# Context spectrum: one matmul a table over stacked high and low rows, in place of three

## The edit

The nonzero rows of a phase's tables are gathered: 39 for the even phase, 38 for the odd. For each phase they are stacked three times along the contraction (high, low, high), as 117 and 114 partitions, and the context rows are stacked in the same order (high, high, low). One matmul a table then sums what three did. The stacked tables are built in the setup, with four small transfers inside SBUF; the stacked context rows come from DRAM with six transfers a sample (every second row) where there were two. TensorE waits for the stacked tables once, at the start of stage A.

```diff
+ZPH = [len(range(ph, CTX, 2)) for ph in range(2)]
...
+            for ph in range(2):
+                sp.dma_start(fz_lo[:, ph, :], T["dft_z"][ph:ph + 2 * ZPH[0] - 1:2, ph * 2 * P:(ph + 1) * 2 * P])\
+                  .then_inc(s_fraw, 16)
...
+            sp.wait_ge(s_flo, 1)
+            for ph, n in enumerate(ZPH):
+                sp.dma_start(fz[n:2 * n, ph, :].bitcast(F32), fz_lo[0:n, ph, :]).then_inc(s_fz, 16)
+                sp.dma_start(fz[2 * n:3 * n, ph, :].bitcast(F32), fz[0:n, ph, :].bitcast(F32)).then_inc(s_fz, 16)
             sp.wait_ge(s_mm, ZT)
             m_w1.load(sp)
...
-        zn = [sb(f"zn{h}", [CTX, D], F32R) for h in "hl"]
+        zn = sb("zn", [P, 2, D], F32R)
...
+            def load_zn(at):
+                for ph, n in enumerate(ZPH):
+                    for k, src in enumerate((zhi, zhi, zlo)):
+                        sp.dma_start(zn[k * n:(k + 1) * n, ph, :].bitcast(F32), src[at, :][ph:CTX:2, :]).then_inc(s_zn, 16)
...
                     sp.wait_ge(s_z, 2 * b + 2)
-                    for h, src in ((0, zhi), (1, zlo)):
-                        sp.dma_start(zn[h][:, :].bitcast(F32), src[bass.ds((b + 1) * CTX, CTX), :]).then_inc(s_zn, 16)
+                    load_zn(bass.ds((b + 1) * CTX, CTX))
...
                 cut = slice(half * DH, (half + 1) * DH)
-                for n in range(4):
-                    m = slice(n * P, (n + 1) * P)
-                    last = product(pe, ffn.side[n // 2][:, (n % 2) * DH:(n % 2 + 1) * DH],
-                                   [(fz[0][0:CTX, 0, m], fz[1][0:CTX, 0, m], zn[0][:, cut], zn[1][:, cut])])
+                for ph in range(2):
+                    r = 3 * ZPH[ph]
+                    for c in range(2):
+                        last = pe.matmul(ffn.side[ph][:, c * DH:(c + 1) * DH], fz[0:r, ph, c * P:(c + 1) * P],
+                                         zn[0:r, ph, cut], start=True, stop=True, skip_group_check=True)
                 last.then_inc(s_z, 1)
...
+            pe.wait_ge(s_fz, 64)
```

More of the change, by code:

```diff
@@ L240, in halves, with setup @@
         return [t.rearrange("p (k n) -> p k n", k=k) for t in (self.split[:, hi], self.split[:, lo], self.raw[:, lo])]
-def setup(nc, T, weights, spectra, tables, b1, zhi, zlo, gpad, const, s_g2, X0, s_x0,
+def setup(nc, T, weights, spectra, tables, fz, s_fz, b1, zhi, zlo, gpad, const, s_g2, X0, s_x0,
           b_cols, s_bcols, ln0, ln1, s_xn, bias_dram, s_bst):
@@ L264, in setup @@
         dft = Place(nc, ctx, "set_dft", 2 * P).halves(0, 1, P)
-        fz, inv = stage_a_tables(tables)
+        inv = stage_a_tables(tables)
         w1, w2 = ffn_weights(weights)
@@ L274, in setup @@
         m_dft = Halves(nc, sem, "dft_g", T["dft_g"], *dft)
-        m_fz = Halves(nc, sem, "dft_z", T["dft_z"], *fz)
+        fz_lo = sb("dft_z_lo", [ZPH[0], 2, 2 * P])
+        s_fraw, s_fhi, s_flo = sem("dft_z_loaded"), sem("dft_z_hi_done"), sem("dft_z_lo_done")
         m_inv = Halves(nc, sem, "dft_inv", T["dft_inv"], *inv)
@@ L365, in _ @@
             sp.dma_start(bp2[:, :], bcast(T["bp2"])).then_inc(s_bp2, 16)
-            for m in (m_dft, m_fz, m_inv):
-                m.load(sp)
+            m_dft.load(sp)
+            for ph in range(2):
+                sp.dma_start(fz_lo[:, ph, :], T["dft_z"][ph:ph + 2 * ZPH[0] - 1:2, ph * 2 * P:(ph + 1) * 2 * P])\
+                  .then_inc(s_fraw, 16)
+            m_inv.load(sp)
             sp.dma_start(g1c[:, :], T["g1"]).then_inc(s_cols, 16)
@@ L474, in _ @@
                 m_wp2.split_hi(act, k)
-            for m in (m_dft, m_fz, m_inv):
-                m.split_hi(act, 0)
+            m_dft.split_hi(act, 0)
+            act.wait_ge(s_fraw, 32)
+            nc.scalar.activation(fz[0:ZPH[0], :, :], fz_lo[:, :, :], ACT.Copy).then_inc(s_fhi, 1)
+            m_inv.split_hi(act, 0)
             for n in range(ZT):
@@ L577, in _ @@
                     m_wp2.split_lo(dve, n)
-                elif n < KH + 3:
-                    (m_dft, m_fz, m_inv)[n - KH].split_lo(dve, 0)
+                elif n == KH:
+                    m_dft.split_lo(dve, 0)
+                elif n == KH + 1:
+                    dve.wait_ge(s_fhi, 1)
+                    nc.vector.tensor_tensor(fz_lo[:, :, :], fz_lo[:, :, :], fz[0:ZPH[0], :, :].bitcast(F32),
+                                            ALU.subtract).then_inc(s_flo, 1)
+                elif n == KH + 2:
+                    m_inv.split_lo(dve, 0)
                 if n == KH + 3:
@@ L787, in stage_a_tables, with stage_a @@
 def stage_a_tables(tables):
-    return tables.halves(0, 1, 4 * P), tables.halves(8 * P, 1, 4 * P)
-def stage_a(nc, T, weights, spectra, tables, b1, s_g2, X0, s_x0, X1, s_ys, zhi, zlo, y_dram, ident, const,
+    return tables.halves(0, 1, 4 * P)
+def stage_a(nc, T, weights, spectra, tables, fz, s_fz, b1, s_g2, X0, s_x0, X1, s_ys, zhi, zlo, y_dram, ident, const,
             next_w1, s_y0, ln0, ln1, s_xn, bias_dram, s_bst, b_bias, s_bias_b):
@@ L848, in _ @@
             sp.dma_start(b2[:, :], bcast(T["b1b"])).then_inc(s_vec, 16)
-            sp.dma_start(zn[0][:, :].bitcast(F32), zhi[0:CTX, :]).then_inc(s_zn, 16)
-            sp.dma_start(zn[1][:, :].bitcast(F32), zlo[0:CTX, :]).then_inc(s_zn, 16)
+            def load_zn(at):
+                for ph, n in enumerate(ZPH):
+                    for k, src in enumerate((zhi, zhi, zlo)):
+                        sp.dma_start(zn[k * n:(k + 1) * n, ph, :].bitcast(F32), src[at, :][ph:CTX:2, :]).then_inc(s_zn, 16)
+            load_zn(slice(0, CTX))
             sp.wait_ge(s_bst[1], 32)
@@ L1064, in z_spectrum @@
                 if half == 0:
-                    pe.wait_ge(s_zn, 32 * b + 32)
+                    pe.wait_ge(s_zn, 96 * b + 96)
                     pe.wait_ge(s_y, NT * b + NT)
@@ L1814, in asb @@
                 return actx.enter_context(nc.sbuf_tensor(n, shape, dt))
-            tables = Place(nc, actx, "tables", 4 * 4 * P)
+            tables = Place(nc, actx, "tables", 2 * 4 * P)
+            fz, s_fz = asb("dft_z", [P, 2, 2 * P], F32R), sem("dft_z_stacked")
             b1 = asb("a_b1", [P, NF])
@@ L1821, in program @@
             s_xn = sem("x_normalised")
-            setup(nc, T, weights, spectra, tables, b1, zhi, zlo, gpad, const, s_g2, X[0], s_x0,
+            setup(nc, T, weights, spectra, tables, fz, s_fz, b1, zhi, zlo, gpad, const, s_g2, X[0], s_x0,
                   b_cols, s_cols, ln0, ln1, s_xn, bias_dram, s_bst)
-            stage_a(nc, T, weights, spectra, tables, b1, s_g2, X[0], s_x0, X[1], s_ys, zhi, zlo, y_dram,
+            stage_a(nc, T, weights, spectra, tables, fz, s_fz, b1, s_g2, X[0], s_x0, X[1], s_ys, zhi, zlo, y_dram,
                     ident[:, :], const, b_w1, s_y0, ln0, ln1, s_xn, bias_dram, s_bst, b_bias, s_bias_b)
```

## The program it belongs to

```python
# x: 16 samples x 512 tokens x 512; ctx: 16 samples x 77 rows x 512; L = 1024
def xattn(z, x, ...):                                   # z = ctx, x = layernorm(x)
    zn = layernorm(z @ W_in + b_in, g_ln, beta_ln)      # 16 x 77 x 512
    fz = rfft(zn, n=2*L, axis=1)                        # the context spectrum
    h = silu(pe @ Wp1 + bp1) @ Wp2 + bp2
    wfh = rfft(window[:, None] * h, n=2*L, axis=0)
    cwhz = irfft(wfh[None] * fz, n=2*L, axis=1)[:, :L]  # a causal convolution
    y = ffn(x, g1, be1, W1a, b1a, W1b, b1b) * cwhz[:, idx]   # idx: every second row
    return ffn(y, g2, be2, W2a, b2a, W2b, b2b)
x = x + xattn(ctx, layernorm(x), ...)
x = x + mixture_of_depths_ffn(layernorm(x), ...)        # top half of the tokens
```

## Baseline

| what | number |
|---|---|
| time, median of 3 runs | 2630.96 us (2629.39 to 2633.1) |
| span of the profiled execution, first to last instruction | 2633.3 us |
| mean granted TensorE clock over the span | 0.977 |
| PE busy | 2490.3 us, 95%, 11026 matmuls |
| VectorE, ScalarE, GpSimd busy | 1528.1 (58%), 972.2 (37%), 709.7 us (27%) |
| 203 to 1030 us, inside stage A (827 us) | PE busy 795.2, VectorE 677.8, ScalarE 372.3 us |
| 147 to 1030 us: PE waiting for GpSimd's `a_prl` before `inverse` | 34.1 us in 15 waits, longest 2.3 us |
| one spectrum matmul on record (77 x 256 moving) | 278 to 288 ns, with ends that overlap |

### Its profile

One profiled execution on the slowest core, in us unless ns is written; L12 is line 12 of the kernel. 1 busy time (PEld: TensorE's weight loads), 2 busy tenths in 40 slices (PEclk: granted clock), 3 DMA queues, 4 the chain that ended last, 5 costly groups with the idle time before them and its releaser, 6 DMA issues. The chain is left out here.

```text
span 2633.3 us, 31900 instructions
## 1 busy us (share of the span) xinstructions
PE 2490.3 (95%) x11026; PEld 2000.3 (76%) x11026; DVE 1528.1 (58%) x2641; ACT 972.2 (37%) x1668; POOL 709.7 (27%) x732
## 2 busy tenths in 40 slices
PE   6889999999999999799999999999899999999996
PEld 4467777777777777578777777787678888888885
DVE  6567788888788887556666666666542222222222
ACT  4544444544434444333333333333342222222221
POOL 4233233333323332224434433443011100110111
PEclk8899999999999999899999999999899999999998
DMA  4721111111111100512222222223203321331233
GB/s 175 237 54 37 53 57 37 37 37 37 37 37 71 39 37 17 207 49 81 95 84 100 84 83 96 80 80 112 101 32 128 112 85 59 127 112 34 110 111 113
DMA packets 103085, 215.24 MB, mean 82 GB/s; under 512 B 9997, under 2 KB 10253, under 8 KB 102648
## 3 DMA queue, kind: packets, MB, share of 16 engines
q1 hardware_dynamic: 92792, 180.99, 19.5%
q0 software_dynamic: 10240, 33.56, 3.6%
HBM read 128.39 MB, written 82.99 MB: 80 GB/s over the span
## 5 line engine op out<-in xcount | busy, mean ns | idle before, releaser
L755 DVE TENSOR_TENSOR cf_hidl<-cf_up,cf_hidh 128x512 fp32r<-128x512 f32 x128 | 88.5, 691 | 510.6 <-ACT cf_hidh L744 510.6
L726 PE MATMUL bf_acc<-weights,bf_hidh 128*128 128x512 f32 x1024 | 346.2, 399 | 1.2 <-DVE weights L181 1.2
L726 PE MATMUL af_acc<-weights,af_hidh 128*128 128x512 f32 x1024 | 345.6, 398 | 0.0
L216 PE MATMUL af_up<-af_xTh,weights 128*128 128x512 f32 x1024 | 323.4, 397 | 1.5 <-DVE af_xTl L769 1.5
L216 PE MATMUL bf_up<-bf_xTh,spectra 128*128 128x512 f32 x1024 | 322.8, 396 | 1.5 <-issue 1.5
L888 POOL TENSOR_TENSOR a_prl<-a_ta,a_prh 128x512 fp32r<-128x512 f32 x96 | 146.1, 1522 | 473.5 <-ACT a_prh L941 473.5
L1001 DVE TENSOR_TENSOR a_tb<-spectra_raw,a_zs 128x512 f32<-128x512 f32 x288 | 260.2, 930 | 3.3
L216 PEld LDWEIGHTS bf_up<-bf_xTh,spectra 128*128 128x128 f32 x1024 | 192.8, 188 | 49.1 <-issue 1.8
L726 PEld LDWEIGHTS bf_acc<-weights,bf_hidh 128*128 128x128 f32 x1024 | 192.4, 188 | 46.2 <-DVE weights L181 1.4
L726 PEld LDWEIGHTS af_acc<-weights,af_hidh 128*128 128x128 f32 x1024 | 192.8, 188 | 45.5
L216 PEld LDWEIGHTS af_up<-af_xTh,weights 128*128 128x128 f32 x1024 | 191.1, 189 | 45.3 <-issue 1.9
(11 more groups left out here) (185 smaller groups left out, 4439.0 us busy)
## 6 DMA issues: line engine op xcount, KB each, us to landing
tokens<-in_x SPq DMA_DIRECT2D x16, 1024.0 KB, 5.5
y_mid<-tokens SPq DMA_DIRECT2D x16, 1024.0 KB, 4.3
tokens<-y_mid SPq DMA_DIRECT2D x16, 1024.0 KB, 7.6
b_x<-in_x SPq DMA_DIRECT2D x16, 1024.0 KB, 5.3
u_mid<-rk_u SPq DMA_DIRECT2D x16, 1024.0 KB, 4.3
tokens<-rows_by_rank SPq DMA_DIRECT2D x16, 512.0 KB, 6.4
rk_u<-u_mid SPq DMA_DIRECT2D x8, 1024.0 KB, 7.7
spectra_raw<-u_mid SPq DMA_DIRECT2D x8, 1024.0 KB, 13.0
```

Source lines behind the costliest of these rows:

```text
L216: last = pe.matmul(out, a, b, start=(n == 0), stop=(n == len(pairs) - 1))
L726: last = pe.matmul(self.acc[t][:, :], a, b, start=(f == 0 and n == 0), stop=(f == self.nf - 1 and n == 2), skip_group_check=True)
L755: self.nc.vector.tensor_tensor(self.hid[1][:, f % 2, :], self.up[f % 2][:, :], self.hid[0][:, f % 2, :].bitcast(F32), ALU.subtract)\
```

## Measured

Change in run time: +0.41%.

The changed kernel takes 2642.22 us (median of 4 runs, 2641.49 to 2645.21) where the kernel before, run beside it, takes 2630.43 us (2629.39 to 2633.1): a ratio of 1.0041, with a 95% interval of 1.0029 to 1.0053. It is slower by about 12 us, though TensorE has less to do. The profiled execution of the changed kernel took 2642.69 us, its span is 2640.9 us.

A forecast was written before the change was run, and what follows sets the result against it. Stage A was held bound by the chain ending in GpSimd's low halves, not TensorE; at most 3 us gained, against 1.6 us for each added slow restart, gave 2630 us, between 2622 and 2644 us.

The forecast's parts named there:

- The removed work: TensorE's spectrum blocks in stage A: 8 of 12 matmuls go, 0.95 us from each of 32 blocks, 30 us in all.
- What of it reaches the end: End of a stage A sample: the chain starts at most about 0.2 us sooner, so 16 x 0.2 = 3 us can be gained.
- The first link: ScalarE's spectrum copy, which starts the chain to the inverse: at most about 0.2 us sooner, since ScalarE is busy until 617.28.
- the rest becomes waiting before the transposes and the inverse: TensorE in stage A: the other 1.7 us saved per sample become more waiting before the transposes and the inverse.
- Half-clock restarts: TensorE at the inverse: about a third of restarts are slow; more idling can add a few, and two more eat the gain.
- The price: A sample whose inverse restarts at the half clock: 59.11 us to the next inverse against 57.53 us, 1.6 us each.
- The slower side as it was put: Inverse restarts: over 3 us of idling makes all half-clock, some ten more samples lose 1.6 us, near 2644 us; slower 0.25.
- the chain between the copy and the inverse: Stage A: spectrum copy, VectorE groups and split, ending in GpSimd's low halves, for which TensorE waits 2.27 us before the inverse.
- The setup's four transfers and the six loads a sample: Transfers in the setup and stage A: said to lie beside work that is longer, with no time charged for them.

## Review

### Why the prediction was wrong

The main cause of the measured 12 us: TensorE, done 0.95 us sooner in each of 32 blocks, finished little sooner, waited instead, and came back from that wait at the half clock in 11 of 14 traced samples where it had been 6 (8.4 us); and VectorE, freed of a wait by the same speed, met a small step of GpSimd that is on the path (5.3 us in the same samples). The setup adds 3 us, and the shorter chain gives some 8 us back. With TensorE kept busy by needless matmuls before the inverse and VectorE held 0.4 us for GpSimd, the same change took 2615.74 us, 14 us less than the kernel before beside it (ratio 0.9945, interval 0.9929 to 0.9962); without the hold it took 2634.65 us (ratio 1.0006), and as it stands 2642.22 us (ratio 1.0041).

Not all of the 14 us is the change's. The same needless matmuls took the kernel before from 2631.68 to 2622.14 us; with them on both sides the change loses 12.5 us without the hold and gains some 4.6 us with it (14.1 against 9.5 us, each below the kernel before beside it). And the parts do not add up by the timed executions: with short blocks alone (the low products left out) the kernel took 2634.01 us, 2.3 us more than before (interval -0.5 to 5.0), with the new transfers alone 3.6 us more (0 to 5.3), together 5.9 of the 12 us. Where the rest comes from no run shows. The two need not be independent: with four transfers moved within the setup, the small step was slow in 13 of 15 samples in place of 5.

- **The removed work.** A spectrum block on TensorE was to fall from 1.42 us by 0.95 us; it fell to 0.47 us. Right.
- **What of it reaches the end.** At most 0.2 us a sample was expected, from ScalarE's copy starting sooner. The copy gained 0.24 us; with 0.22 us from the statistics and 0.08 us behind them, an undisturbed sample is 0.55 us shorter (56.98 against 57.53 us). The first link was read rightly; the gain was larger, about 8 us in 15 samples in place of 3 us, because the statistics were on the path too. That the rest becomes waiting before the transposes and the inverse was right: 0.7 us on average where there was none, and 2.6 us in place of 2.27.
- **Half-clock restarts.** A restart is TensorE's return to work behind its wait before the inverse. The step that failed in size is "more idling ahead of them can make a few more so, at 1.6 us each, and two more eat the gain". The price was right: 13.50 us from the restart to ScalarE's next copy of a spectrum becomes 14.9 to 15.1 us. The number was not: 6 of 14 restarts were slow before, behind waits of 2.27 us, and 11 after, behind waits of 2.6 us, one of them for twice as long, 8.4 us in all. With eight needless matmuls in that wait no restart was slow, in the kernel before (2622.14 against 2631.68 us) and in the changed one. The Trainium skill, page "TensorE: Matmul & The Clock Gate", section "HAM oscillation — how this bites in real kernels", tells of a kernel that pays the cold restart again and again because it waits between bursts of matmuls. The traces agree in kind, with granted clocks of 0.88 and 0.78 over the 14 us behind a slow restart against 1.00 behind the others.
- **The slower side as it was put.** It was to come by every restart falling to the half clock, near 2644 us. The time came close to that by luck, out of another sum: not every restart fell, and two terms that the prediction lacked or put at nothing, the small step and the setup, made up the rest.
- **GpSimd's small step.** The prediction took the chain between the copy and the inverse as fixed. It is not: VectorE had waited 0.72 us for ScalarE's half of the tile f = 3, and with that gone its group starts 0.8 us sooner after the statistics. GpSimd's product of 128x4 elements then takes 1.58 us in some samples, 5 of 15 in the profiled execution, in place of 0.60 us before and 0.38 us in the others; each costs 1.33 us. A slow step ends 0.06 us behind the third VectorE operation that ends beside it, a quick one, but for the last sample's, behind the first. With VectorE held back by 0.4 us it takes 0.30 us or less in all 15. The Trainium skill, page "GPSIMD Engine Reference", section "1. Specifications", says that GpSimd's access to SBUF is shared with VectorE, with contention when a VectorE instruction has two SBUF inputs. VectorE's group consists of such instructions, so the trace fits it; that this sharing is what holds the step was not shown apart.
- **The setup.** "The setup's four transfers and the six loads a sample lie beside work that is longer" failed for the four transfers, a term put at nothing. They hold the one transfer queue for 3.1 us ahead of stores that the setup's end waits for, and the bias products, later work of TensorE in the setup, come 38.1 us behind the start of the last context product in place of 35.0 us. With the old amount of TensorE work and all the new transfers the kernel took 3.6 us more than before; with those four issued in a gap of the queue TensorE reached the bias products 3.0 us sooner. The six loads a sample did lie beside longer work: with them, but the old TensorE work, a sample took 57.53 us as before.

The sum put together from the traces: 3 us in the setup, 6.1 us in 14 samples (8.4 clock, 5.3 small step, 7.5 gained), and 1.3 us in the first sample, which has a slow step as well, with 0.9 us more in the fifteenth: 11.3 us, against 11.8 us between the medians. It rests on one execution of each kernel, so the close agreement may be luck. The two profiled spans differ by less, 7.6 us, because the profiled execution of before is a long one: its first sample starts only 1.0 us ahead of the changed kernel's, and from the sixteenth inverse to the end it takes 1566.4 us, where the seven other traces take 1562.6 to 1565.1 us. Its span alone is 2633.3 us, while its timed runs, which count some 1.8 us more than a span in the changed kernel's runs, are 2629.39 to 2633.1 us.

### What to carry to other kernels

Before taking work from a busy engine, look whether it waits further on for another engine: if so, the work removed becomes waiting, and here that waiting was dearer than the work (30 us of TensorE work gone, the kernel 12 us slower). Follow each operation that starts sooner by the change and ask what runs beside it then; here a lost wait of 0.7 us on one engine cost 1.3 us on another. And a small transfer is not free where it stands: four of 38 to 39 KB held the queue for 3.1 us, and the loads and stores behind them came that much later.

### What the runs showed of the hardware that was not expected

- Work that does nothing can pay: eight needless 128x512 matmuls a sample, 2.03 us of TensorE in a wait of 2.27 us, made the kernel before 9.5 us faster (2622.14 against 2631.68 us), with no restart at the half clock.
- One GpSimd operation on 128x4 elements takes 0.30, 0.38, 0.60 or 1.58 us, by when VectorE's operations beside it end: in 120 steps of eight traces it ends 0.06 us behind one of them, in the 36 slow steps behind the third. Why it misses the first two is not shown. Two samples whose VectorE operations stand within about 0.01 us of each other against the statistics show 0.38 and 1.58 us. Moving four transfers within the setup, ahead of all these samples, went with a change from 5 steps of 1.58 us in 15 to 13.
- A transfer of 38 or 39 KB inside SBUF held the transfer queue for 0.57 to 0.95 us at its issue.
